# A graph network's source strips are built once and stored, and its node products run without a stage

## The chip, the cores and the metric

The kernel runs on one core of one Trainium2 chip, as one launch. Its time is the device time of that core in microseconds. PE is TensorE, DVE is VectorE, ACT is ScalarE, POOL is GpSimd, SP is SyncE, which issues most transfers.

## What is computed

Four graph layers on 6250 nodes of 64 features and 200,000 edges. Ahead of each stands a layer norm with a relu, and its result is added to x:

```
h = max(layernorm(x), 0);  x = x + L0(h)   # graph convolution, twice
h = max(layernorm(x), 0);  x = x + L1(h)   # attention over a node's incoming edges
h = max(layernorm(x), 0);  x = x + L2(h)   # directed SAGE, twice
h = max(layernorm(x), 0);  x = x + L3(h)   # edge-gated network
# L1
edges = h[src] @ We + We_b
logit = mish(edges @ Ws + Ws_b + h[dst] @ Wr + Wr_b) @ Wa + Wa_b
w = exp(logit - segment_max(logit, dst)[dst]);  w = w / segment_sum(w, dst)[dst]
out = segment_sum(w * edges, dst)
# L2, one of its two convolutions
out = h @ w_self + b + 0.5 * mean_in(h) @ w_s2d + 0.5 * mean_out(h) @ w_d2s
# L3
x_t = leaky_relu(h @ W1n + b1n) @ W2n + b2n
e_t = leaky_relu(edge_attr @ W1e + b1e) @ W2e + b2e
out = layernorm(h + segment_sum(x_t[src] * e_t * dp_scale, dst) * res_w) * gamma + beta
```

## The kernel before

Nodes are padded to NT = 49 blocks of P = 128. Edges are sorted by source block and destination block into 49 × 49 cells of up to 128 edges. An edge's place within its block is kept in `sloc_d` (source) and `dloc_d` (destination), one row of 6272 bf16 for each block. A row, broadcast over 128 partitions and compared with the partition's number `lane_p`, gives a one-hot strip of 128 × 6272, with which PE gathers: features of a block's nodes times the strip are the features of its edges. That comparison is called a pick here.

The stages run one after another, with a barrier between. The stages that the change touches:

- `rank`, `sort`: edge gates e_t are computed and ranked, and the edges sorted. Between other loads SP zeroes the gate table `gate_b` in pieces of 1 MB.
- `move_gates`: POOL carries gates from the order in which they were computed into `gate_b`, in 49 groups beside other stages. A group is 4 loads (L195), 4 copies of indices (L203) and 32 indirect transfers (L210), 40 instructions. The table `MOVES` says which groups belong to which stage.
- `node_product` (n1, s1, s2, n3): a product of all nodes with weights, in 7 turns of NB = 7 blocks. In a turn DVE copies the block into `hst` (L1721), PE transposes it (L1667), ACT copies the result out of PSUM into `hT` (L1697, L1698), PE multiplies (L1685; n3 has a hidden layer ahead, L1673, with DVE's L1725 behind it), DVE copies PSUM into `stage` (L1734) and from there into the tables that the next stage reads (L1744); for n1 and n3 SP also stores the stage to DRAM. Turns don't overlap: there is one `hT` and one `ps_x`. n1 makes three tables, s1 and s2 one, n3 one.
- `l1_attend`, the attention's first half: 49 blocks of 7 chunks. Picks of sources and destinations (L2484), gathers on PE (L2539, L2545), mish on ACT and DVE, and the logits of each edge. SP loads the rows of block J+2 into one of three buffers (L2408) and stores the logits (L2416). The groups of moves from `MOVES["attend"]` run on POOL beside it.
- `l1_peaks`: logits are transposed into a table in SBUF, [source, destination] of blocks.
- `l1_gather`, the second half: again 49 blocks of U = 7 chunks, for each destination block. The number of a block is known ahead for the first 13 and the last 12, the 24 between run in a loop of 2 turns of 12. Sources' strip: SP's row_s (L2789), DVE's pick_s (L2819), gather on PE (L2942), weights and scaling on ACT (L2978, L2989, L2992), remainder on DVE (L2867: the bf16 remainder of a message, whose low half POOL's L3019 makes), scatter on PE (L2953). Destinations' strip, for the segment maximum: dst_row on SP (L2793), pick_d (L2824) in the single buffer `row_d`, and spread_of on PE (L2929: 49 small products). Maxima: ends_of on PE (L2917: 49 small products), peaks_of on DVE (L2839 to L2847), shift_of on DVE (L2856, L2861), expo on ACT (L2978). hots_of (L2832) makes the one-hot strips of destinations for the scatter, two blocks ahead. All of this for block J+1 or J+2 is threaded between the chunks of block J by the number u of the chunk. Quoted from `step` on DVE, where a remainder stands in each chunk:

```
if more:
    if u == 1:
        peaks_of(i, J + 1)
    if u == 2:
        pick_d(i, J + 1)
    if u == 4:
        shift_of(i, J + 1)
    if u == 5:
        pick_s(i, J + 1)
```

- `sweep` 2 to 5: h times the adjacency, 49 strips through a ring of buffers (L1405, L1410).
- `l3_blocks`, the last network: 49 blocks of 7 chunks, pick (L3179), gather (L3237), product with the gates (L3204), remainder (L3195) and POOL's low half (L3286), scatter (L3252). SP loads the rows (L3143) and the gates (L3150).

## Time and profile before

| | us |
|---|---|
| runs, median of 3 (lowest, highest) | 6662.7 (6661.37, 6663.45) |
| profiled execution, its own time | 6669.7 |
| its span | 6668.1 |
| PE, DVE busy in the span | 4859.2 (73%), 3907.1 (59%) |
| POOL, ACT busy | 3167.6 (48%), 2088.3 (31%) |
| mean of TensorE's granted clock | 0.826 of full |

An engine's busy share is a mean over stages that each have another limit, so it doesn't tell what a change in one stage is worth. The stages lie in the span as follows: first half of the attention 2362 to 3246 us, second half 3320 to 4383, the sweeps of the third layer with their node products 4423 to 5618, n3 5651 to 5759, the last network 5762 to 6618. The node product n1 stands at 2276 to 2358.

### The profile page before, as it was taken

The page shows a single profiled execution, that of the slowest core. Times are in us where ns is not written, and L with a number is a line of the kernel's source. Part 1 is how long each engine was busy: PE and PEld are TensorE (multiplying, and loading weights), DVE is VectorE, ACT ScalarE, POOL GpSimd, SP SyncE. Part 2 cuts the span into 40 slices and gives each one's busy share as a digit, 9 for nine tenths or more (in the row PEclk, how much of TensorE's full clock was granted, in tenths as well). Part 3 has the DMA queues.
Part 4 walks back from the last instruction along what each step waited for, and adds up shares of the span by engine and source line. Part 5 has one row for each costly group of instructions (what it writes and reads, how often), then busy time and mean ns, then how long its engine had stood idle before and what let it go on. Part 6 is the DMA issues. An engine that isn't in the chain of part 4 may idle for free. (4 is left out here: it accounts for less than half of the span.)

```text
span 6668.1 us, 149829 instructions
## 1 busy us (share of the span) xinstructions
PE 4859.2 (73%) x58935; PEld 3380.5 (51%) x58935; DVE 3907.1 (59%) x4081; ACT 2088.3 (31%) x5585; POOL 3167.6 (48%) x2864
## 2 busy tenths in 40 slices
PE   1556777775879668888477877749896997577765
PEld 1444666665434334444277767634443543366664
DVE  6778988888110366666687667940002002588887
ACT  0222236775000068888565445620000000000000
POOL 0000008885647167750166555727563663166664
PEclk8667988887889689999777777869996988587787
DMA  5996446775979466655143333419994986255553
GB/s 172 316 312 220 165 146 262 279 285 226 328 258 365 138 218 226 229 215 184 71 185 149 137 136 137 176 61 364 329 338 166 363 321 223 84 190 190 189 185 127
DMA packets 538289, 1444.34 MB, mean 217 GB/s; under 512 B 83014, under 2 KB 400648, under 8 KB 477576
## 3 DMA queue, kind: packets, MB, share of 16 engines
q1 hardware_dynamic: 445322, 1283.50, 53.8%
q0 software_dynamic: 65856, 102.87, 4.6%
q10 hardware_dynamic: 26656, 51.39, 2.1%
q8 instruction: 348, 5.70, 0.3%
q14 instruction: 107, 0.88, 0.0%
HBM read 1084.81 MB, written 352.74 MB: 216 GB/s over the span
## 5 line engine op out<-in xcount | busy, mean ns | idle before, releaser
L210 POOL DMA_INDIRECT gate_b<-mv_rows,mv_idx x1568 | 1768.4, 1128 | 520.0 <-issue 478.1
L1405 PE MATMUL ps_h<-ring,h 128*128 128x512 bf16 (+1 forms) x4116 | 863.3, 363 | 182.5 <-DMA ring<-adjT_s 147.4
L3019 POOL TENSOR_TENSOR g_msg<-g_msg 128x455 f32<-128x455 f32 x343 | 599.1, 1752 | 394.0 <-DVE g_msg L2867 394.0
L1405 PEld LDWEIGHTS ps_h<-ring,h 128*128 128x128 bf16 x4116 | 387.8, 100 | 625.3 <-issue 264.3
L2989 ACT ACTIVATE g_msg<-g_psg,g_expw 128x64 f32<-128x64 f32 x2401 | 533.1, 349 | 469.5 <-PE g_psg L2942 437.3
L3286 POOL TENSOR_TENSOR q_msg<-q_msg 128x448 f32<-128x448 f32 x343 | 478.8, 1401 | 322.2 <-DVE q_msg L3195 322.2
L1455 DVE COPY high<-ps_h 128x512 f32<-128x512 f32 x42 | 29.1, 692 | 996.7 <-PE ps_l L1410 996.7
L1444 ACT COPY low<-ps_l 128x448 f32<-128x448 f32 x42 | 22.4, 532 | 1597.8 <-PE ps_l L1410 1597.8
L1410 PE MATMUL ps_l<-ring,h 128*64 128x448 bf16 x4116 | 445.7, 356 | 0.0
L840 POOL IOTA f_spare_i<- 128x8 int32 x1 | 0.1, 134 | 915.7 <-POOLq L106 915.7
L2867 DVE TENSOR_TENSOR g_msg<-g_msg 128x455 f32<-128x455 f32 x343 | 356.9, 1051 | 106.4 <-ACT g_msg L2992 105.7
L2942 PE MATMUL g_psg<-h,g_rows 128*128 128x64 bf16 x7203 | 315.7, 206 | 76.6 <-DVE g_rows L2819 71.1
L3237 PE MATMUL q_psg<-h,q_rows 128*128 128x64 bf16 x7203 | 320.6, 207 | 68.6 <-DVE q_rows L3179 68.6
L3237 PEld LDWEIGHTS q_psg<-h,q_rows 128*128 128x128 bf16 x7203 | 308.1, 108 | 83.3 <-issue 40.0
L2942 PEld LDWEIGHTS g_psg<-h,g_rows 128*128 128x128 bf16 x7203 | 299.3, 107 | 91.2 <-DVE g_rows L2819 80.3
L195 POOL DMA_DIRECT2D mv_rows<-gate_d x196 | 112.9, 576 | 484.5 <-issue 388.1
L980 ACT ACTIVATE m_strip<-m_ps 128x896 bf16<-128x896 f32 x343 | 309.1, 928 | 69.6 <-PE m_ps L955 67.8
L2555 PE MATMUL b_psl<-b_work,b_wa 128*14 128x512 f32 (+1 forms) x686 | 326.9, 559 | 2.6 <-DVE b_work L2491 2.6
L1410 PEld LDWEIGHTS ps_l<-ring,h 128*64 128x64 bf16 x4116 | 208.0, 109 | 222.1 <-issue 110.7
L2491 DVE SCALAR_TENSOR_TENSOR b_work<-b_work,b_psz 128x512 f32<-128x512 f32 (+1 forms) x343 | 215.9, 630 | 168.9 <-ACT b_work L2603 167.8
L3275 ACT COPY q_outs<-q_pso 128x192 f32<-128x192 f32 x49 | 15.7, 320 | 850.7 <-PE q_pso L3252 850.7
L3195 DVE TENSOR_TENSOR q_msg<-q_msg 128x448 f32<-128x448 f32 x343 | 276.4, 806 | 0.0
(389 smaller groups left out, 10603.4 us busy)
## 6 DMA issues: line engine op xcount, KB each, us to landing
ring<-adjT_s SPq DMA_DIRECT2D x196, 1568.0 KB
ring<-adj_s SPq DMA_DIRECT2D x98, 1568.0 KB
adj_s<-m_strip SPq DMA_DIRECT2D x49, 1568.0 KB
adjT_s<-m_strip SPq DMA_DIRECT2D x49, 1568.0 KB
g_rows<-sloc_d SPq DMA_DIRECT2D x49, 1568.0 KB, 7.5
g_rowd<-dloc_d SPq DMA_DIRECT2D x49, 1568.0 KB, 6.7
q_rows<-sloc_d SPq DMA_DIRECT2D x49, 1568.0 KB, 6.6
q_gates<-gate_b SPq DMA_DIRECT2D x343, 224.0 KB, 2.7
```

The costliest lines, as they stand in the source:

```text
L210: nc.gpsimd.indirect_dma_start(gate_b, bass.IndirectOffsetOnAxis(ap=mv_idx[:, b, k:k + 1], axis=0), mv_rows[:, b, k * D:(k + 1) * D], None ...
L980: nc.scalar.activation(unit_of(j, u), rows, ACT.Copy, accum_out=part).then_inc(act_out, 1)
L1405: nc.tensor.matmul(sums(ps_h[:, bank, h], h), h3[:, k, 0:P], moving(t, h), start=k == 0, stop=k == NT - 1)
L1410: mm = nc.tensor.matmul(into, h3[:, k, P:P + D], side(t, h), start=k == 0, stop=k == NT - 1)
L2555: nc.tensor.matmul(ps_l[:, J % 2, 0:w], wa[:, u, :], work[:, ring(J, u), 0:w], start=u == 0, stop=u == U - 1, skip_group_check=True).then_ ...
L2867: nc.vector.tensor_tensor(msg[:, b, 1, :], msg[:, b, 0, :], upper(b, 0), ALU.subtract).then_inc(rest, 1)
L2942: mm = nc.tensor.matmul(ps_g[:, b, k * D:(k + 1) * D], rows_s[:, J % 2, n * P:(n + 1) * P], h3[:, n, part * D:(part + 1) * D], start=part ...
L2989: nc.scalar.activation(msg[:, b, 0, k * C1:k * C1 + D], ps_g[:, b, k * D:(k + 1) * D], ACT.Copy, scale=expw[:, J % 2, n:n + 1])
L3019: nc.gpsimd.tensor_tensor(msg[:, b, 2, :], msg[:, b, 1, :], upper(b, 1), ALU.subtract).then_inc(last, 1)
L3195: nc.vector.tensor_tensor(msg[:, b, 1, :], msg[:, b, 0, :], upper(b, 0), ALU.subtract).then_inc(rest, 1)
L3237: mm = nc.tensor.matmul(ps_g[:, b, k * D:(k + 1) * D], rows[:, J % 2, n * P:(n + 1) * P], h3[:, n, part * D:(part + 1) * D], start=part == ...
L3286: nc.gpsimd.tensor_tensor(msg[:, b, 2, :], msg[:, b, 1, :], upper(b, 1), ALU.subtract).then_inc(last, 1)
```

## The change

- `MOVES`: "attend" gets 15 groups in place of 11; the four sweeps behind it 4 each in place of 5.
- The zeroing of `gate_b` is issued once per half turn instead of twice in the rank stage, and twice per turn instead of once in the sort.
- `node_product`: PE transposes straight from `h_sb`, one turn ahead of its products, into two buffers; DVE evicts PSUM straight into the tables. `stage`, `hst` and the stores to DRAM are gone (they are made in `l1_edges` and `l3_edges`, which don't run on this graph).
- `l1_attend`: SP stores each picked source strip to a new table `src_hot` in DRAM (1.57 MB a block).
- `l1_gather` and `l3_blocks` load their source strip from `src_hot`; `pick_s` and the last network's `pick` are gone.
- `l1_gather`: other places for pick_d, peaks, shift (DVE), ends, spread (PE) and expo (ACT). The logits table is [destination, source].

```
-MOVES = {... "attend": (18, 29), "sweep2": (29, 34), "sweep3": (34, 39), "sweep4": (39, 44), "sweep5": (44, 49)}
+MOVES = {... "attend": (18, 33), "sweep2": (33, 37), "sweep3": (37, 41), "sweep4": (41, 45), "sweep5": (45, 49)}
...                       # rank: SP
-                        for z in range(2):
-                            zero(sp, zero_gate, (i * 4 + (2 * b + z)) * ZW)
+                        zero(sp, zero_gate, (i * 2 + b) * ZW)
...                       # node_product: PE
+                    def turn(i):
+                        if i >= 2:
+                            pe.wait_ge(moved, 2 * (i - 1))
                         for j in range(NB):
-                            tr = nc.tensor.transpose(ps_x[:, j // 4, ...], hst[:, j, :], ident[:])
+                            tr = nc.tensor.transpose(ps_x[:, i % 2, j // 4, ...], h_sb[:, i * NB + j, :], ident[:])
                         tr.then_inc(turned, 1)
...
+                    for i in range(NBLK):
+                        if i + 1 < NBLK:
+                            turn(i + 1)
+                        product(i)
...                       # node_product: DVE
-                        for b in range(banks):
-                            ct.did(nc.vector.tensor_copy(stage[...], ps_m[...]))
-                        for cols, keep_in in local:
-                            nc.vector.tensor_copy(keep_in[:, nodes, :], stage[:, :, cols]).then_inc(sw_chain, 1)
+                        for n, table in enumerate(into):
+                            for kept, rows in pieces(n, table, i):
+                                if hidden:
+                                    last = nc.vector.tensor_add(kept, rows, bias)
+                                else:
+                                    last = nc.vector.tensor_copy(kept, rows)
+                        last.then_inc(taken, 1)
...                       # l1_attend: SP
+                    def save(i, J):
+                        sp.wait_ge(picks, i * 30 + (5 * J + 3))
+                        sp.nop(nofuse=True)
+                        sp.dma_start(src_hot[bass.ds(block_of(i, J), 1)].rearrange("a p s -> p (a s)"), rows_s[J % 3]) \
+                            .then_inc(saved[J % 3], 16)
+
                     def step(i, J, final=False):
+                        save(i, J)
                         if J > 0:
                             sp.wait_ge(summed, chunk(i, J))
+                            sp.nop(nofuse=True)
+                            sp.wait_ge(saved[(J - 1) % 3], i * 32 + 16 * ((J - 1) // 3 + 1))
                             sp.nop(nofuse=True)
...                       # l1_gather: SP
                     def row_s(i, J):
-                        line = sloc_d[bass.ds(number(i, J), 1)].rearrange("a s p -> a (s p)")
-                        sp.dma_start(rows_s[:, J % 2, :], line.to_broadcast([P, NT * P])).then_inc(rows_in[J % 2], 16)
+                        line = src_hot[bass.ds(number(i, J), 1)].rearrange("a p s -> p (a s)")
+                        sp.dma_start(rows_s[:, J % 2, :], line).then_inc(rows_in[J % 2], 16)
...                       # l1_gather: DVE
                                 if u == 1:
+                                    pick_d(i, J + 1)
+                                if u == 2:
                                     peaks_of(i, J + 1)
-                                if u == 2:
-                                    pick_d(i, J + 1)
-                                if u == 4:
+                                if u == 5:
                                     shift_of(i, J + 1)
-                                if u == 5:
-                                    pick_s(i, J + 1)
...                       # l1_gather: PE
-                            if u == 0 and more:
+                            if u == 1 and more:
                                 ends_of(i, J + 1)
...
-                            if u == 3 and more:
+                            if u == 5 and more:
                                 spread_of(i, J + 1)
...                       # l1_gather: ACT
-                            if u == 5 and more:
+                            if u == 6 and more:
                                 expo(i, J + 1)
...                       # l3_blocks: SP as row_s above; DVE:
                                 if u == 4:
                                     spread(i, J + 1, slice(12, NT2 // GP), J == 0)
-                                    pick(i, J + 1)
...                       # PE, both stages
-                            pe.wait_ge(picks_s, number(i, J, 1))
+                            pe.wait_ge(rows_in[J % 2], i * 96 + (16 * (J // 2) + 16))
```

DVE's order in one block of the second half (each row a line of the code, an operation and its tile; `g_msg` is the remainder, `g_rowd` pick_d, `g_rows` pick_s, `g_best` to `g_most` the peaks, `g_shift` the shift, `h_all` and `g_hot` strips of hots), before:

```order
L2867 TENSOR_TENSOR g_msg<-g_msg 128x455
L2824 TENSOR_SCALAR g_rowd<-g_rowd,lane_p 128x6272
L2867 TENSOR_TENSOR g_msg<-g_msg 128x455
L2832 TENSOR_TENSOR h_all<-g_iota,ids 128x3072
L2867 TENSOR_TENSOR g_msg<-g_msg 128x455
L2856 TENSOR_REDUCE g_best<-g_psm 128x49
L2861 TENSOR_TENSOR g_shift<-ends_c,g_best 128x49
L2867 TENSOR_TENSOR g_msg<-g_msg 128x455
L2819 TENSOR_SCALAR g_rows<-g_rows,lane_p 128x6272
L2867 TENSOR_TENSOR g_msg<-g_msg 128x455
L2832 TENSOR_TENSOR h_all<-g_iota,ids 128x3328
```

and now, from pick_d on (lines are 2 higher):

```order
L2826 TENSOR_SCALAR g_rowd<-g_rowd,lane_p 128x6272
L2869 TENSOR_TENSOR g_msg<-g_msg 128x455
L2841 TENSOR_REDUCE g_best<-g_psm 128x49
L2842 TENSOR_SCALAR g_lack<-g_psm 128x49
L2843 TENSOR_TENSOR g_best<-g_best,g_lack 128x49
L2846 TENSOR_REDUCE g_most<-g_best 128x1
L2849 TENSOR_TENSOR g_most<-g_most 128x1 x2
L2869 TENSOR_TENSOR g_msg<-g_msg 128x455
L2834 TENSOR_TENSOR h_all<-g_iota,ids 128x3072
L2869 TENSOR_TENSOR g_msg<-g_msg 128x455 x2
L2858 TENSOR_REDUCE g_best<-g_psm 128x49
L2863 TENSOR_TENSOR g_shift<-ends_c,g_best 128x49
```

pick_d stood behind the peaks and stands ahead of them, the shift has moved by one remainder, and pick_s is gone.

PE's order in the same stage (gather `g_psg`, scatter `g_pso`, ends with `peak`, spread with `g_most`), before:

```order
L2942 MATMUL g_psg<-h,g_rows 128x64 x21
L2917 MATMUL g_psm<-peak,h_all 128x4 x49
L2953 MATMUL g_pso<-g_msg,t_all 128x195 x7
L2942 MATMUL g_psg<-h,g_rows 128x64 x21
L2953 MATMUL g_pso<-g_msg,t_all 128x195 x7
L2942 MATMUL g_psg<-h,g_rows 128x64 x21
L2953 MATMUL g_pso<-g_msg,t_all 128x195 x7
L2942 MATMUL g_psg<-h,g_rows 128x64 x21
L2953 MATMUL g_pso<-g_msg,g_hot 128x195 x7
L2929 MATMUL g_psm<-g_most,g_rowd 128x3 x49
```

and now:

```order
L2941 MATMUL g_psg<-h,g_rows 128x64 x21
L2916 MATMUL g_psm<-peak,h_all 128x4 x49
L2952 MATMUL g_pso<-g_msg,t_all 128x195 x7
L2941 MATMUL g_psg<-h,g_rows 128x64 x21
L2952 MATMUL g_pso<-g_msg,t_all 128x195 x7
L2941 MATMUL g_psg<-h,g_rows 128x64 x21
L2952 MATMUL g_pso<-g_msg,g_hot 128x195 x7
L2941 MATMUL g_psg<-h,g_rows 128x64 x21
L2952 MATMUL g_pso<-g_msg,g_hot 128x195 x7
L2941 MATMUL g_psg<-h,g_rows 128x64 x21
L2952 MATMUL g_pso<-g_msg,g_hot 128x195 x7
L2928 MATMUL g_psm<-g_most,g_rowd 128x3 x49
```

The ends stood behind a block's first gather and stand behind its second; between ends and spread there were three further gathers and are four.

PE's order in n1 (transposes `ps_xn`, products `ps_mn`), now:

```order
L1661 MATMUL ps_xn<-ident,h_all 64x128 x7
L1856 MATMUL ps_mn<-ws,weT 65x64
L1661 MATMUL ps_xn<-ident,h_all 64x128 x7
L1680 MATMUL ps_mn<-wcatn,hTn 128x192 x7
L1661 MATMUL ps_xn<-ident,h_all 64x128 x7
L1680 MATMUL ps_mn<-wcatn,hTn 128x192 x7
```

Before, each turn's transposes stood right ahead of its own products; now two transposes are issued before the first product.

## Rows read from the trace of the kernel before

**Rows 1.** Table by stretch: length, then busy time and instructions of each engine, granted clock, share and rate of transfers
```profile
2276.00:2358.00 82.00, 45.65 (x147) 37.86 (x147) 26.28 (x57) 6.67 (x14) 0.00 (x0) 0.50 0.21 52
2362.00:3246.00 884.00, 761.20 (x9800) 365.68 (x9800) 558.42 (x940) 759.32 (x1425) 438.41 (x442) 0.97 0.57 207
2450.00:2940.00 490.00, 436.78 (x5665) 209.37 (x5664) 310.70 (x538) 432.53 (x820) 367.82 (x381) 0.99 0.63 228
3320.00:4383.00 1063.00, 811.54 (x14406) 731.00 (x14406) 819.16 (x935) 564.41 (x2842) 652.59 (x441) 0.77 0.39 150
4423.00:4479.00 56.00, 34.48 (x147) 28.92 (x147) 10.29 (x22) 6.68 (x14) 0.00 (x0) 0.50 0.00 0
4492.00:4750.00 258.00, 243.88 (x1666) 124.37 (x1664) 17.43 (x35) 3.73 (x7) 165.82 (x196) 0.96 0.93 336
5651.00:5759.00 108.00, 57.96 (x175) 37.15 (x175) 26.34 (x50) 13.52 (x28) 0.00 (x0) 0.50 0.07 14
5762.00:6618.00 856.00, 590.53 (x9604) 535.27 (x9604) 751.12 (x839) 15.67 (x49) 524.76 (x440) 0.79 0.55 184
```

**Rows 2.** Timeline of an unrolled block, second half: start, us, engine, line, tiles, idle before
```profile
3517.27 0.25 ACT L2978 ACTIVATE g_expw<-g_shift 128x49 f32<-128x49 f32 x1
...
3524.49 0.30 DVE L2839 TENSOR_REDUCE g_best<-g_psm 128x49 f32<-128x147 f32 x1
...
3525.97 0.77 DVE L2847 TENSOR_TENSOR g_most<-g_most 128x1 f32<-128x1 f32 x2
...
3528.70 1.85 DVE L2824 TENSOR_SCALAR g_rowd<-g_rowd,lane_p 128x6272 bf16<-128x6272 bf16 x1
...
3530.65 1.36 PE L2929 MATMUL g_psm<-g_most,g_rowd 128*128 128x3 bf16 x49
...
3531.76 1.74 DVE L2832 TENSOR_TENSOR h_all<-g_iota,ids 128x3072 bf16<-128x3072 bf16 x1
...
3534.37 0.82 PE L2953 MATMUL g_pso<-g_msg,t_all 128*128 128x195 bf16 x7 [0.46 <-POOL g_msg L3019]
...
3535.99 0.24 ACT L2978 ACTIVATE g_expw<-g_shift 128x49 f32<-128x49 f32 x1
```

**Rows 3.** Timeline of a block in the loop, second half
```profile
3740.94 0.25 ACT L2978 ACTIVATE g_expw<-g_shift 128x49 f32<-128x49 f32 x1
...
3746.45 6.53 PE L2917 MATMUL g_psm<-peak,h_all 128*128 x49 [2.10 <-DVE h_all L2832]
...
3753.01 0.31 DVE L2839 TENSOR_REDUCE g_best<-g_psm 128x49 f32<-128x147 f32 x1 [4.76 <-PE g_psm L2917]
...
3757.05 0.63 DVE L2867 TENSOR_TENSOR g_msg<-g_msg 128x455 f32<-128x455 f32 x1 [2.61 <-ACT g_msg L2992]
...
3764.89 0.24 ACT L2978 ACTIVATE g_expw<-g_shift 128x49 f32<-128x49 f32 x1
```

**Rows 4.** Groups by line, DVE: busy us, mean ns of one, idle before
```profile
L2867 DVE TENSOR_TENSOR g_msg<-g_msg 128x455 f32<-128x455 f32 x343 | 356.9, 1051 | 106.4 <-ACT g_msg L2992 105.7 <-issue 0.8
```

**Rows 5.** Transfers: KB each, median us to landing; then the gates' loads, 6100 to 6200
```profile
g_rowd<-dloc_d SPq DMA_DIRECT2D x49, 1568.0 KB, 6.7
...
DMA to landing us min/median/max: 2.4/2.7/6.8
```

**Rows 6.** Timeline of the node products n1 and n3
```profile
2279.41 4.85 PE L1685 MATMUL ps_mn<-wcatn,hTn 65*128 65x192 f32 x14 [1.04 <-ACT hTn L1698]
...
2284.30 1.75 DVE L1734 COPY stagen<-ps_mn 128x384 f32<-128x384 f32 x4 [7.75 <-PE ps_mn L1685]
...
5664.74 3.25 PE L1685 MATMUL ps_mn<-w2nn,act_hn 128*128 128x64 f32 x14 [2.26 <-DVE act_hn L1725]
```

**Rows 7.** Timeline of one block of the last network
```profile
6168.72 2.45 POOL L3286 TENSOR_TENSOR q_msg<-q_msg 128x448 f32<-128x448 f32 x1 [0.63 <-DVE q_msg L3195]
...
6170.31 2.52 DVE L3179 TENSOR_SCALAR q_rows<-q_rows,lane_p 128x6272 bf16<-128x6272 bf16 x1
...
6179.88 0.63 DVE L3204 TENSOR_TENSOR q_msg<-q_psg,q_gates 128x448 f32<-128x448 f32 x1 [1.14 <-PE q_psg L3237]
```

More of the change, by code:

```diff
@@ L1715, in _ @@
                     dve.wait_ge(wl, loads[0])
-                    def turn(i, first):
-                        nodes = bass.ds(i * NB, NB)
-                        if not first:
-                            dve.wait_ge(turned, i)
-                        nc.vector.tensor_copy(hst[:], h_sb[:, nodes, :]).then_inc(copied, 1)
+                    ct = Steps(dve, chain)
+                    for i in range(NBLK):
                         if hidden:
-                            dve.wait_ge(hid_out, i * 2 + 2)
+                            dve.wait_ge(hid_out, 2 * i + 2)
+                            if i:
+                                dve.wait_ge(made, i)
                             for half in range(2):
@@ L2367, in l1_attend @@
             rows_in = [sem(f"b_rows{b}") for b in range(3)]
+            saved = [sem(f"b_saved{b}") for b in range(3)]
             stored = [sem(f"b_store{b}") for b in range(2)]
@@ L2452, in _ @@
                         sp.wait_ge(stored[b], 48 * (25 - b))
+                    for b in range(3):
+                        sp.wait_ge(saved[b], 16 * len(range(b, NT, 3)))
                 @block.gpsimd
@@ L2893, in _ @@
                     pick_d(0, 0)
-                    pick_s(0, 0)
                     peaks_of(0, 0)
@@ L3112, in l3_blocks @@
             ps_o = c.enter_context(nc.psum_tensor("q_pso", [P, 2, 512], F32))
-            pl, pieces, picks, hots, gath, prod, rest, last, scat, outed, summed = (
-                sem(f"q_{n}") for n in ("pool", "pieces", "picks", "hots", "gathered", "product", "rest", "last", "scattered", "outed",
+            pl, pieces, hots, gath, prod, rest, last, scat, outed, summed = (
+                sem(f"q_{n}") for n in ("pool", "pieces", "hots", "gathered", "product", "rest", "last", "scattered", "outed",
                                         "summed"))
```

172 lines of the change are left out of this document (80 added, 92 removed).

## The prediction, made before the run

> **What bounds the kernel now.** I read the table of engines by stretch first [rows 1]: it shows which stage has which limit. The attention's first half (one representative stretch, 2450 to 2940) has ACT busy 432.5 and PE 436.8 of 490 us, with the transfers at 228 GB/s, share 0.63. Its second half (3320 to 4383) has no engine over 819 of 1063 us: it is bound by a chain through several. A sweep (4492 to 4750) has PE busy 243.9 of 258 with transfers at share 0.93 and 336 GB/s. The four node products have PE busy about half of the time, at the granted clock 0.50, which is 1.2 GHz. The last network (5762 to 6618) has DVE busy 751.1 of 856.
>
> Then I read the timeline of single blocks of the second half. There are 49: 25 unrolled (13 ahead of the loop, 12 behind), 24 in the loop. An unrolled one takes 18.72 us, from one `expo` (L2978) to the next, 3517.27 to 3535.99 [rows 2]; one in the loop 23.95, 3740.94 to 3764.89 [rows 3]. The reader should see why: in the loop the 49 small products of `ends_of` (L2917) take 6.53 us, DVE's L2839 waits 4.76 us for them, and the next remainder another 2.61.
>
> **Second half of the attention.** Per block it loses `pick_s`, a comparison over 128x6272 bf16 that equals `pick_d` in form (1.85 us, [rows 2]), and its chain is re-ordered: pick_d one place earlier, peaks and spread later. There is one buffer for the destination row, and SP loads it only after the spread has read the last one. So a new cycle has to be added up:
> - row landing 6.7 [rows 5]; pick_d 1.85; one remainder 1.05 (mean of 343, [rows 4]); peaks 3524.49 to 3526.74, 2.25; one remainder 1.05; from the hots' start 3531.76 to the end of the scatter at 3535.19, 3.43; spread 1.36 [rows 2]. Sum 17.7, against 18.72: −1.0 × 25 = −25. If only DVE's work counted, a block would fall by pick_s and some 0.5 us of waits, to 16.4; if the landing is later by 1 us, nothing is gained.
> - in the loop the cycle through `ends_of`: 6.53; then scatter, gather and scale up to the remainder at 3757.05, counted from 3752.98, 4.07 [rows 3]; 1.05; 3.43; spread 1.36; five pieces on PE between spread and the next ends (gather, scatter, gather, scatter, gather) at 0.82, 4.1. Sum 20.5; I take 21.2, 0.7 more, since the pieces in this sum are rows at the full clock, and the stage's granted clock is 0.77 [rows 1]. That is −2.75 × 24 = −66, which I round with the first term to −90. From both sides: −5 (both cycles late by a microsecond or more) to −160 (16.4, and 19.7 in the loop).
>
> The load of the source strip replaces a broadcast of one row, at the same size; SP issues it most of a block ahead of its use, 18 us against a landing like the destination row's 6.7 [rows 5]. I cost it at nothing; it is covered by some ten microseconds of other blocks' work, and would cost the excess if that went. The logits by block make `shift_of`'s read contiguous and ACT's few copies ahead strided; I leave both at nothing, within 20 us.
>
> **Last network.** DVE is the limit, so 49 picks (L3179, 2.52 us, [rows 7]) come off the path. Behind them DVE waits 1.14 us for PE in the same block [rows 7], and PE itself stood behind the pick. So the price lies between 1.85 (the same form undisturbed, [rows 2]) and 2.52 + 1.14 = 3.66: −91 to −179. I take 2.8, the pick itself and a quarter of the wait: **−137**. What could hold it back is the gate load behind the strip's: it lands up to 6.8 us after issue [rows 5], which is 2.8 chunks of the 2.4 us that a seventh of a 17 us block is.
>
> The pick's row is longer than 1.85 because GpSimd's L3286 still ran until 6171.17 [rows 7]: 0.86 of waiting, then 1.66 of work. The Trainium skill (SBUF — State Buffer, "SBUF: two separate sides") says that VectorE and GpSimd hold a shared port pair exclusively, for a whole instruction. By that rule the 0.86 isn't freed but handed to the next operation with two SBUF inputs, and the term would be some 2.3 × 49 = 113, not 137.
>
> **Node products.** A turn now has transposes (1.67 us on PE, from 45.65/7 less 4.85, [rows 1, 6]), ACT's copies, products, DVE's copies out of PSUM into a stage and from there into tables, one behind another, 7 turns each. After, transposes run ahead of the last turn's products, in two buffers, with the stage gone; the stores of the tables to DRAM go too, and nothing here waited for them.
> - n1: products 4.85, then DVE's evictions stand between two turns: 1.75 for four copies of 384 now [rows 6], 2.2 for the six strided ones, and 0.1. 7.15 × 7 + 1.7 at the start = 52 against 82: −30. At the full clock 4.7 a turn: −47. I take −34.
> - s1, s2: evictions hide beside transposes, so PE's 34.48 us [rows 1] count: 36 of 56 with the start, −20; at full clock half of that, −37. I take −25 each, −50.
> - n3: PE 57.96/7 = 8.28 a turn [rows 1] and the 2.26 of waiting for act_h [rows 6], which stays: 10.5 × 7 + 7 (weights' landing and start) = 81 of 108: −27. At full clock 6.4 a turn, −56. I take −36.
> Together **−120**, between −97 (all low) and −177 (all high). I stay near the low end, because n1 and n3 keep a hole in each turn, and today's turns never left 0.50.
>
> **First half of the attention.** It gets 49 stores of 1.57 MB and four more groups of gate moves (15 for 11), which come out of sweeps. Now 228 GB/s, moves included; a block, 200 of the 9,800 products, takes 17.3 us (5,665 in 490), so the stores add 1.57 MB in 17.3 us, 91: 319 GB/s, under a sweep's 336 [rows 1]. On SP's queue a block has 3.14 MB of rows and 1.57 of strip, 14 us of 17.3 at 336. POOL: 381 instructions in 490 us are 9.5 groups of 40, 51.5 us each, 15 take 772 of 884. What stands behind the new waits on SP are the rows of block J+2 and the stores of logits; picks need the rows two blocks later. So it should fit, barely: **+5**, from 0 to +40.
>
> **Sweeps** 2 to 5 lose one group of moves in five. PE is busy 243.9 of 258 and POOL 165.8 [rows 1]; what PE is idle is mostly its first load: **−3** (0 to −12). **Zeroing** moves 26 stores of 1 MB from the rank stage to the sort, where DVE's work covers it in both: 0. With the sort's cover gone it would cost 26 MB at 336 GB/s, +77; I count −10 to +15.
>
> **Sum**: −90 − 137 − 120 + 5 − 3 = −345 against the profiled execution, 6669.7 us: 6324.7. That execution is 7.0 above the runs' median, so I predict 6318. About 0.2% is what measuring this kernel can tell from no change.
>
> **Rivals**
> - *The forecast's case* (0.60): 6240 to 6380.
> - *A: the destination row sets the cycle* (0.15). Single-buffered, reloaded after a later spread, needed by an earlier pick: the cycle above of 17.7 leaves 1 us only. For it: the strip's load is issued in the same block, and a landing behind it is later than 6.7. Against: 6.7 is the median with such a load there already [rows 5]. With nothing gained in the whole stage: 6408.
> - *B: PE's clock rises* (0.12). In the products and in the last network, PE's holes get smaller; its granted clock is 0.50 and 0.79 now [rows 1]. With all products at full clock 57 us more, 6261; with the last network's wait gone as well, 42 more, 6219. The Trainium skill (TensorE: Matmul & The Clock Gate, "What's actually happening") says that the throttled state is the default and that activity releases it. The rows bear it out so far as the sweeps, with PE busy 95%, have 0.96, and products, busy 55 to 62%, have 0.50.
> - *C: transfers bind the first half* (0.09). A block moves 228 × 17.3 = 3.94 MB, and 1.57 more; if strips stored beside indirect moves get 290 GB/s instead of a sweep's 336, a block takes 19.0: +1.7 × 49 − 5 = 78, 6396.
> - *D: slower than before* (0.03). One mechanism: SP's `save` stands ahead of the rows of J+2, each waits for the last save, and the picks come late in all 49 blocks. It decides when a block grows by 345/49 = 7.0, to 24.3 us, which is 5.51 MB at under 227 GB/s: the strips would have to add nothing to today's rate. At 25 us a block: 6318 + 7.7 × 49 − 5 = 6690. Against: share 0.63 leaves over a third of the engines' time.
> - *Nothing gained* (0.01): picks replaced by an equal wait for the strips; it needs landings of 17 us.
>
> **The numbers.** The forecast is the likeliest case's, 6318. The range 6230 to 6430 takes in A, most of C and the near part of B; what it leaves out is D, the far parts of B and C, and a little of the forecast's own case, under 2 in 10 together. All cases but D and the last are faster by far more than 0.2%: 0.96; within 0.2% 0.01; slower 0.03.
>
> **What would show it.** Second half: DVE's waits on L2826 (for the destination row), 17.7 and about 21 us a block from one expo to the next; a wait of several microseconds there is rival A. Last network: 14.3 us a block; DVE busy 12.8 of it. Products: about 52, 31, 31, 72 us, and their granted clock. First half: 17.3 us a block, no wait of L2484 for its rows. Wrong makes it above all a clock at another level in the products or the last network, and the destination row landing later than 6.7.

## The result and the profile after

| | before | changed |
|---|---|---|
| runs, median (lowest to highest), us | 6662.4 (6661.4 to 6663.5) | 6266.1 (6252.9 to 6275.0) |
| ratio to before, 95% interval | | 0.940 (0.939 to 0.942) |
| profiled execution, its span | 6669.7, 6668.1 | 6263.5, 6261.8 |
| mean granted clock | 0.826 | 0.855 |

The change is worth 396 us between medians, where 345 were forecast; 6266 lies inside the range. It is a miss of 52 us in size (61 between the profiled executions, 6263.5 where 6324.7 was added up), most of it from two terms. The table of engines by stretch of the changed kernel, in the order of [rows 1] (n1, first half, second half, s1, a sweep, n3, last network; columns as there):

```profile
2268.00:2324.00 56.00, 44.71 (x149) 38.99 (x149) 15.15 (x45) 6.68 (x14) 0.00 (x0) 0.50 0.01 1
2325.00:3200.00 875.00, 759.30 (x9800) 366.23 (x9800) 562.52 (x940) 759.31 (x1425) 592.66 (x602) 0.97 0.83 309
3273.00:4203.00 930.00, 800.60 (x14406) 740.48 (x14406) 662.76 (x887) 563.92 (x2842) 518.67 (x442) 0.78 0.46 172
4243.00:4277.00 34.00, 31.31 (x147) 29.08 (x147) 5.93 (x8) 6.68 (x14) 0.00 (x0) 0.50 0.00 1
4290.00:4550.00 260.00, 243.37 (x1666) 124.67 (x1664) 17.30 (x35) 3.73 (x7) 132.88 (x157) 0.95 0.91 329
5433.00:5508.00 75.00, 54.59 (x175) 37.24 (x175) 17.19 (x29) 13.53 (x28) 0.00 (x0) 0.50 0.01 2
5509.00:6208.00 699.00, 475.62 (x9604) 443.86 (x9604) 643.81 (x790) 15.46 (x49) 534.03 (x440) 0.96 0.64 225
```

| term | forecast | measured in the two traces |
|---|---|---|
| second half of the attention | −90 | −133 (1063 to 930) |
| last network | −137 | −156 (856 to 699) |
| node products, gaps to their neighbours included | −120 | −114 (n1 −35, s1 −22, s2 −22, n3 −35) |
| first half | +5 | −9 (884 to 874) |
| sweeps 2 to 5 | −3 | +5 |
| all else | 0 | +1 |

The products kept the granted clock 0.50, and fell as PE's and DVE's work at that level says. In the last network the clock went from 0.79 [rows 1] to 0.96, and DVE lost 107 us of work but 156 us of time.

An unrolled block of the second half, in the timeline of the changed kernel (start, us, engine, line, tiles, idle before). L2826 is pick_d, L2841 to L2849 the peaks, L2834 the hots, L2928 the spread, L2800 the issue of the next destination row:

```profile
3450.93 1.85 DVE L2826 TENSOR_SCALAR g_rowd<-g_rowd,lane_p 128x6272 bf16<-128x6272 bf16 x1 [1.51 <-DMA g_rowd<-dloc_d]
...
3453.24 0.31 DVE L2841 TENSOR_REDUCE g_best<-g_psm 128x49 f32<-128x147 f32 x1
...
3454.76 0.36 DVE L2849 TENSOR_TENSOR g_most<-g_most 128x1 f32<-128x1 f32 x2
...
3455.57 1.75 DVE L2834 TENSOR_TENSOR g_hot<-g_iota,ids 128x3072 bf16<-128x3072 bf16 x1
...
3459.30 1.49 PE L2928 MATMUL g_psm<-g_most,g_rowd 128*128 128x3 bf16 x49
...
3460.87 0.33 SPq L2800 DMA_DIRECT2D g_rowd<-dloc_d  x1
...
3467.44 2.31 DVE L2826 TENSOR_SCALAR g_rowd<-g_rowd,lane_p 128x6272 bf16<-128x6272 bf16 x1 [0.43 <-DMA g_rowd<-dloc_d]
```

This is the cycle that the prediction added up, pick to pick: 1.85, then 0.46 to the peaks, 1.88, 0.45 to the hots, 3.73 to the spread, 1.49, 0.08 to the issue, and 6.57 to the next pick, which waits for the landing. Together 16.5. The block ahead of it took 18.0, with 2.20 for the pick and 7.67 from issue to the next pick; the unrolled blocks average 17.1. DVE waits for that landing 48 times:

```profile
L2826 DVE TENSOR_SCALAR g_rowd<-g_rowd,lane_p 128x6272 bf16<-128x6272 bf16 x49 | 99.2, 2024 | 77.6 <-DMA g_rowd<-dloc_d 77.6
```

A block in the loop, same kernel, same columns (L2869 is the remainder, L2916 the ends):

```profile
3684.10 0.63 DVE L2869 TENSOR_TENSOR g_msg<-g_msg 128x455 f32<-128x455 f32 x1 [2.10 <-ACT g_msg L2991]
...
3684.65 1.75 DVE L2834 TENSOR_TENSOR g_hot<-g_iota,ids 128x3072 bf16<-128x3072 bf16 x1
...
3688.11 1.37 PE L2928 MATMUL g_psm<-g_most,g_rowd 128*128 128x3 bf16 x49
...
3692.91 6.55 PE L2916 MATMUL g_psm<-peak,g_hot 128*128 x49 [0.28 <-DVE g_hot L2834]
...
3696.60 1.85 DVE L2826 TENSOR_SCALAR g_rowd<-g_rowd,lane_p 128x6272 bf16<-128x6272 bf16 x1 [1.90 <-DMA g_rowd<-dloc_d]
```

Here the cycle runs from the end of one block's ends (3680.01) to the end of the next one's (3699.46), 19.45 us, against 23.95 in [rows 3]. The ends' 6.55 are a third of it. The wait for the destination row, 1.90, lies beside them, and the earlier spread below shows that it costs nothing here. So the two kinds of block have different cycles, and different remedies.

### The profile page after: what moved, and what is told of

It reads as the page before. It is cut to its first block and busy times, and to the rows that moved or that the text cites. A ratio compares the mean times of both kernels' runs of the same rounds, so it can differ in the third digit from the quotient of the medians.

```text
span 6261.8 us, 149363 instructions
## 1 busy us (share of the span) xinstructions
PE 4717.4 (75%) x58935; PEld 3294.4 (53%) x58935; DVE 3616.6 (58%) x3920; ACT 2090.1 (33%) x5585; POOL 3076.3 (49%) x2864
## 5 line engine op out<-in xcount | busy, mean ns | idle before, releaser
L3018 POOL TENSOR_TENSOR g_msg<-g_msg 128x455 f32<-128x455 f32 x343 | 470.4, 1378 | 395.1 <-DVE g_msg L2869 395.0
L2869 DVE TENSOR_TENSOR g_msg<-g_msg 128x455 f32<-128x455 f32 x343 | 299.6, 886 | 100.2 <-ACT g_msg L2991 95.7
L3188 DVE TENSOR_TENSOR q_msg<-q_msg 128x448 f32<-128x448 f32 x343 | 293.7, 857 | 0.0
L3228 PE MATMUL q_psg<-h,q_rows 128*128 128x64 bf16 x7203 | 272.2, 195 | 20.1 <-DVE q_iota L3173 20.1
L3228 PEld LDWEIGHTS q_psg<-h,q_rows 128*128 128x128 bf16 x7203 | 259.1, 99 | 21.2 <-DVE q_iota L3173 20.3
L926 DVE CAST m_strip<-m_ps 128x896 bf16<-128x896 f32 x196 | 209.8, 1088 | 74.4 <-PE m_ps L960 65.7
```

The source lines that it names most:

```text
L2869: nc.vector.tensor_tensor(msg[:, b, 1, :], msg[:, b, 0, :], upper(b, 0), ALU.subtract).then_inc(rest, 1)
L3018: nc.gpsimd.tensor_tensor(msg[:, b, 2, :], msg[:, b, 1, :], upper(b, 1), ALU.subtract).then_inc(last, 1)
L3188: nc.vector.tensor_tensor(msg[:, b, 1, :], msg[:, b, 0, :], upper(b, 0), ALU.subtract).then_inc(rest, 1)
L3228: mm = nc.tensor.matmul(ps_g[:, b, k * D:(k + 1) * D], rows[:, J % 2, n * P:(n + 1) * P], h3[:, n, part * D:(part + 1) * D], start=part == ...
```

## The experiments

All ratios are to the kernel before, with 95% intervals; the changed kernel has 0.940 (0.939 to 0.942).

**The second half's order put back.** Is the gain the pick's or the order's?

```
-                                if u == 1:
-                                    pick_d(i, J + 1)
-                                if u == 2:
-                                    peaks_of(i, J + 1)
-                                if u == 5:
+                                if u == 1:
+                                    peaks_of(i, J + 1)
+                                if u == 2:
+                                    pick_d(i, J + 1)
+                                if u == 4:
                                     shift_of(i, J + 1)
...      # PE: ends at u == 0, spread at u == 3; ACT: expo at u == 5
```

> The changed kernel with the second half's threading put back to the places of before (peaks at chunk 1, pick of the destinations at 2, shift at 4, ends behind the first gather, spread behind the fourth, exponentials at 5); pick_s stays gone. Theory 1 (each block is one cycle of dependences, and the new order makes the unrolled block a cycle over the destination row's landing): the row's load gets two chunks more slack, its wait on the pick goes to about nothing, but pick and peaks stand behind one another ahead of the spread, as before: unrolled blocks 17.5 to 18.5 us where the new order has 17.0, looped ones 21 to 22 where it has 19.5, stage 970 to 990 against 930, kernel +40 to +60. Theory 2 (the stage follows DVE's work, and the removed pick did it all): stage within 10 us of 930, kernel the same.

Measured 0.945 (0.943 to 0.947), 6300 us. The second half, by stretch:

```profile
3272.00:4252.00 980.00, 796.79 (x14406) 728.76 (x14406) 734.68 (x887) 557.68 (x2842) 597.53 (x442) 0.80 0.43 163
```

It takes 979 us. So 84 us are there without the order, and the order gave 49. The 84 are called the pick's here; this run also keeps the strip's load from DRAM and the [destination, source] table, whose own parts no run separates. The kernel is 34 us slower than the changed one, where at least 40 was expected: in its profile s1 took 12 us less and the sweeps 11, and the edit touches neither. Looped blocks are 22.2 us, just above the 21 to 22 of theory 1, and 19.5 in the new order. But unrolled blocks are 16.9 in the old order, where I expected 17.5 to 18.5, against 17.1: there the order gives nothing, and what they gained on 18.7 came with the pick's removal. The order's 49 us are 65 in the 24 looped blocks (2.7 each) less 16 elsewhere, 10 of these at the starts: the first two blocks take 19.8 and 17.8 us for 15.1 and 15.2, and the loop's restart 28.1 for 25.1.

**Spread one chunk earlier.** Is it the destination row that binds the unrolled blocks?

```
-                            if u == 5 and more:
+                            if u == 4 and more:
                                 spread_of(i, J + 1)
```

> The changed kernel with spread_of on PE one chunk earlier (behind the fifth gather instead of the sixth), so that SP reloads the destination row one chunk earlier. Theory 1 (destination row's cycle binds the unrolled blocks alone): the 77.6 us that DVE's pick of the destinations waits for its row fall under 20; unrolled blocks fall from 17.0 to 15.5 to 16.3, looped blocks stay at 19.5 since their cycle goes through the ends' 6.55 us; stage -15 to -40. Theory 2 (the row's wait is slack, the pace comes from DVE, ACT and the clock): the wait moves to another line, stage within 8 us of 930.

Measured 0.931 (0.930 to 0.933), 6206 us. The stage, and what the trace says of the tile `g_rowd` (time and times that its engine sat idle for the landing; 77.6 and 48 in the changed kernel):

```profile
3273.00:4161.00 888.00, 776.53 (x14406) 715.21 (x14406) 720.30 (x887) 564.12 (x2842) 583.77 (x442) 0.83 0.48 180
```

```profile
  DMA g_rowd<-dloc_d: 24.0, 21
```

887 us, −43. Unrolled blocks go from 17.1 to 15.5, looped ones stay at 19.4. Theory 1 stands, with 24 us of the wait left where I said under 20, and 43 us where I said 15 to 40. Of the kernel's 60 us some 14 more lie in the sweeps, which the edit doesn't touch.

**A tile of its own for a block's peaks.** Is it the ends' run-time addresses that bind the looped blocks?

```
+                    def take(i, J):                                   # on ACT, at chunk 0
...
+                        mine = peak[:].rearrange("p (s d) a -> p d s a", d=NT)[:, bass.ds(number(i, J), 1)]
+                        nc.scalar.copy(own[:, J % 2].unsqueeze(1), mine).then_inc(owned, 1)
...
-                            rows = own[:, bass.ds(number(i, J), 1), n, :].rearrange("p d a -> p (d a)")
-                            mm = nc.tensor.matmul(tops[:, n, :], hot[J % 3][:, n // GP, :, n % GP], rows, ...)
+                            mm = nc.tensor.matmul(tops[:, n, :], hot[J % 3][:, n // GP, :, n % GP], own[:, J % 2, n, :], ...)
...      # PE waits for `owned` ahead of them
```

> The changed kernel with ACT copying the block's 49 x 4 peaks into a small tile of its own each block, so that the 49 products of ends_of read fixed addresses in the loop too. Theory 1: ends 6.55 -> about 1.4 us in the looped blocks, which then have the unrolled ones' cycle: 19.5 -> 17.0 to 17.3, x 24 = -53 to -60 us. Theory 2 (loops cost by themselves, in other instructions too): the looped blocks stay above 18.5, under -25 us.

Measured 0.928 (0.926 to 0.930), 6187 us. The stage by stretch, and the ends of a block in the loop:

```profile
3268.00:4132.00 864.00, 682.99 (x14406) 653.00 (x14406) 662.93 (x887) 573.95 (x2891) 521.62 (x442) 0.81 0.50 185
```

```profile
3700.62 1.37 PE L2917 MATMUL g_psm<-g_own,t_all 128*128 128x4 bf16 x49 [0.81 <-ACT g_own L2984]
```

6.55 us have become 1.37. The stage is 863, −67; looped blocks take 17.0, like the unrolled. Theory 1 stands; it had −53 to −60, and the 7 us beyond are the block at the loop's restart, 21.2 for 28.1. Within a block the loop cost nothing here but its 49 computed addresses.

**A spare pick in the last network.** What was the pick there worth, and through what? DVE makes the same comparison on a tile that nobody uses; PE doesn't wait for it.

```
                                 if u == 4:
                                     spread(i, J + 1, slice(12, NT2 // GP), J == 0)
...
+                                    nc.vector.tensor_scalar(spare[:], spare[:], lane_p[:, 0:1], None, ALU.is_equal).then_inc(idle, 1)
```

> The changed kernel with a comparison of the same size on a spare tile at the pick's old place in the last network; PE does not wait for it. It does no part of the result. Theory 1 (the last network is bound by DVE's work; the higher granted clock came from PE no longer standing behind the pick): +1.9 to +2.5 us a block, +90 to +125 in all, granted clock of the stage stays at 0.90 or more, DVE's waits for PE under 55 us. Rival (the clock fell with the length of the block, whoever makes it long): +140 to +155, clock back near 0.79, DVE's waits for PE back near 100 us.

Measured 0.959 (0.957 to 0.961), 6399 us: +133 on the changed kernel's runs. The stage is back at 854 us, before the change 856, though the strip still comes from DRAM. By stretch, then the timeline of a block:

```profile
5500.00:6353.00 853.00, 577.05 (x9604) 533.15 (x9604) 750.06 (x839) 15.47 (x49) 523.14 (x439) 0.79 0.54 185
```

```profile
5905.60 2.52 DVE L3208 TENSOR_SCALAR q_spare<-q_spare,lane_p 128x6272 bf16<-128x6272 bf16 x1
...
5910.31 1.30 PE L3248 MATMUL q_pso<-q_msg,t_all 128*128 128x192 bf16 x7 [2.40 <-POOL q_msg L3282]
...
5912.77 0.62 DVE L3199 TENSOR_TENSOR q_msg<-q_psg,q_gates 128x448 f32<-128x448 f32 x1 [0.90 <-PE q_psg L3233]
...
5915.18 0.63 DVE L3199 TENSOR_TENSOR q_msg<-q_psg,q_gates 128x448 f32<-128x448 f32 x1 [1.14 <-PE q_psg L3233]
```

My theory falls, the rival holds. The kernel's +133 lies between the two ranges (up to 125, from 140), but the stage grew by 155, its clock is back at 0.79, and DVE waits 96.9 us for PE in it. PE does not wait for this pick, and still DVE waits 0.90 and 1.14 us in this block. While DVE compares, no remainder is made, so POOL and then PE stand for 2.40 us. The pieces behind that take 1.30 us in place of 0.77, and DVE waits for them. The wait of PE for the pick, on which I had put the clock, was not needed for it.

**The same, with PE kept at work in the gaps.** Is it the clock that makes DVE wait?

```
                         for u in range(U):
                             gather(i, J, u)
+                            for k in range({6: 26, 0: 38}.get(u, 0)):
+                                nc.tensor.matmul(ps_d[:, 0:P], identb[:], identb[:], start=True, stop=True)
```

> The kernel with the spare comparison in the last network (stage 854 us, granted clock 0.79, DVE's waits for PE 97 us), and PE given products of a constant matrix by itself in the two gaps that the comparison leaves it: 38 (about 2.2 us) behind a block's first gather and 26 (1.5 us) behind its last; results unused. DVE's work is the same. Theory 1 (the gap in PE's work lets its clock fall, and the slow pieces behind it are the second half of the pick's price): granted clock back to 0.93 or more, DVE's waits for PE back to about 50 us, stage 854 -> 800 to 825. Rival (DVE's waits come from the dependences, not the clock): waits stay near 97 us or grow, stage 850 to 880.

Measured 0.961 (0.959 to 0.962), 6407 us, no faster. By stretch, and a block:

```profile
5503.00:6355.00 852.00, 656.65 (x12740) 621.20 (x12740) 754.73 (x839) 15.63 (x49) 530.02 (x441) 0.96 0.54 187
```

```profile
5909.30 2.52 DVE L3209 TENSOR_SCALAR q_spare<-q_spare,lane_p 128x6272 bf16<-128x6272 bf16 x1
...
5911.45 2.29 PE L3257 MATMUL q_psd<-identb 128*128 128x128 bf16 x38
...
5917.86 0.62 DVE L3200 TENSOR_TENSOR q_msg<-q_psg,q_gates 128x448 f32<-128x448 f32 x1 [1.00 <-PE q_psg L3234]
```

The clock is at 0.96 as wanted, and the stage is 852 us. DVE's waits for PE are 79 us, between theory 1's 50 and the rival's 97. By the total the rival has won; the single blocks say more. Three of four now take 15.9 to 17.2 us, most often 15.9, where the spare pick alone gives 17.1 in each. The fourth, behind the loop's restart, takes mostly 19.4 to 20.7 and gives it all back. It was no longer than the others without the 128 added instructions a block on PE. One of them, in the trace:

```profile
5946.86 1.30 PE L3234 MATMUL q_psg<-h,q_rows 128*128 128x64 bf16 x21 [2.34 <-issue]
5947.97 3.20 PE L3257 MATMUL q_psd<-identb 128*128 128x128 bf16 x38
...
5952.52 0.62 DVE L3200 TENSOR_TENSOR q_msg<-q_psg,q_gates 128x448 f32<-128x448 f32 x1 [3.08 <-PE q_psg L3234]
```

PE stands for 2.3 to 3.4 us ahead of the first gather at each of the 11 restarts, which it does at none of them with the spare pick alone, and DVE then waits for the gather that stands behind the 38 added products, 3.08 us here. So the added products lengthen this block; why PE stands at the restart was not tested. So a block's pick was worth 17.1 − 13.75 = 3.3 us: 1.15 by the clock (17.05 to 15.9), and 2.2 by the rest (15.9 to the changed kernel's 13.75). The 1.15 is read from the blocks away from the restart, not from the stage's total.

**The first half's part alone**, in the kernel before: 49 stores and 15 groups of moves.

```
+MOVES = {... "attend": (18, 33), "sweep2": (33, 37), ...}
...
+                        sp.dma_start(src_hot[bass.ds(block_of(i, J), 1)].rearrange("a p s -> p (a s)"), rows_s[J % 3]) \
+                            .then_inc(saved[J % 3], 16)
...      # and SP's waits for `saved`
```

> The kernel before with only the first half's part of the change: its 49 strip stores (read by nobody), their waits on SP, and the new table of gate moves (15 groups beside the first half, 4 beside each later sweep). Theory 1 (the transfers have room): first half 870 to 890 us as against 884 before and 874 in the changed kernel, at about 309 GB/s, blocks still 16.6 us; sweeps within 5 us of before each; kernel within 0.3%. Rival (the waits for the strips hold the rows back): blocks of 17.5 us or more, +45 or more.

Measured 0.9994 (0.9985 to 1.0004), 6668 us: no difference. The first half is 884 us, as before. So the stores and the moves cost nothing, but the 874 of the changed kernel don't come from them either.

**Strips stored twice.** How far away was the limit of transfers?

```
+                        sp.dma_start(src_two[bass.ds(block_of(i, J), 1)].rearrange("a p s -> p (a s)"), rows_s[J % 3]) \
+                            .then_inc(saved[J % 3], 16)
```

> The changed kernel storing each source strip twice, to two tables (the second is read by nobody). It looks for the price at which the first half becomes bound by transfers. Demand would be 309 + 87 = 396 GB/s. Theory 1 (about 340 GB/s is what this mix of broadcast loads, stores and indirect moves gets, as in the sweeps): a block's 6.9 MB take 20 us, stage +130 to +190. Rival (there is room up to 400): stage +0 to +20.

Measured 0.941 (0.939 to 0.942), 6273 us. The first half, and s1 (to which I come below):

```profile
2329.00:3227.00 898.00, 761.58 (x9800) 367.22 (x9800) 556.77 (x940) 761.75 (x1425) 595.34 (x602) 0.96 0.96 389
4263.00:4286.00 23.00, 19.09 (x147) 16.84 (x147) 5.98 (x9) 6.68 (x14) 0.00 (x0) 0.87 0.01 2
```

+23 us, not +130 to +190. Theory 1 took a sweep's 336 GB/s for a limit; it was what the sweep asked for. This stage moves 389, and 411 from 2420 to 2910, where the share reads 1.01; at that point the first 23 us are lost, 3 more than the rival's 20.

**The old table of moves**, in the changed kernel.

```
-MOVES = {... "attend": (18, 33), "sweep2": (33, 37), ...}
+MOVES = {... "attend": (18, 29), "sweep2": (29, 34), ...}
```

> The changed kernel with the old table of gate moves: 11 groups beside the first half and 5 beside each of the sweeps 2 to 5. Theory 1 (neither place is bound by them): first half within 5 us of 874, each pair of sweeps within 5 us of 517 and 519, kernel within 0.2% of the changed one. Rival (a group costs a sweep what it takes in transfers): sweeps +3 us each, kernel +10 to +15.

Measured 0.937 (0.935 to 0.939), 6252 us. It is 14 us less than the changed kernel has, and the intervals touch; a gain from the new table is not to be seen, and the rival, +10 to +15, is out. The profiled execution has 872 us for the first half and 528 and 517 for the pairs of sweeps. The 528 is 12 over the changed kernel's, so single profiles don't settle a few microseconds of a sweep.

**PE at work ahead of the node products.** Their clock stood at 0.50 although PE is busy 31.3 of 34 us in s1. In the old order's run, and in the one with doubled stores, the same s1 had 0.89 and 0.87 and took 21.4 us in place of 33.2. Can that level be had on purpose?

```
+                        for k in range(WARM[tag]):          # norm phase, PE: 280 ahead of n1 and n3, 560 ahead of s1
+                            nc.tensor.matmul(warm[:, 0:P], identb[:], identb[:], start=True, stop=True)
```

> The changed kernel with products of a constant matrix by itself on PE (bf16, 128 columns, results unused) in the three norm phases that stand ahead of n1, s1 and n3, where PE was idle; they end before the phase does. s2 has none ahead, as a control. In the changed kernel each product stage ran at a granted clock of 0.50 with PE busy up to 95%, and in one run s1 had 0.89 by itself and took 21.4 us in place of 33.2. Theory 1 (the level at the start is kept as long as PE has work close behind): s1 20 to 22 us at 0.9 or more, n1 49.5 + 3 -> 36 to 42, n3 74.5 -> 48 to 55, s2 unchanged at 33.2; sum -40 to -50. Rival (the gap of the barrier and of the weights' landing brings it back to 0.50): stages unchanged, 0.

Measured 0.938 (0.936 to 0.939), 6256 us, −10 on the changed kernel with overlapping intervals. By stretch: norm ahead of n1, n1, norm ahead of s1, s1, n3:

```profile
2247.00:2266.00 19.00, 17.51 (x272) 17.33 (x269) 18.37 (x9) 0.25 (x1) 0.00 (x0) 0.87 0.01 2
2272.00:2323.00 51.00, 42.76 (x142) 37.61 (x141) 13.59 (x44) 5.72 (x12) 0.00 (x0) 0.50 0.00 0
4207.00:4241.00 34.00, 33.14 (x560) 33.00 (x560) 32.78 (x13) 1.53 (x2) 0.00 (x0) 0.94 0.01 2
4245.00:4280.00 35.00, 31.32 (x147) 29.07 (x147) 6.05 (x9) 6.68 (x14) 0.00 (x0) 0.50 0.01 1
5435.00:5511.00 76.00, 54.19 (x175) 36.97 (x175) 17.35 (x30) 13.52 (x28) 0.00 (x0) 0.51 0.01 2
```

The clock was up and fell back: ahead of s1 PE stood idle 5.4 us, in n1 3.6 us for the weights. The rival holds in this form.

**All three together.**

> The changed kernel with the three things together: spread_of one chunk earlier, the block's peaks copied to a tile of their own, and the products ahead of n1, s1 and n3. Alone, the early spread brought the second half from 930 to 887, the tile to 863. Theory 1 (two separate cycles): looped blocks lose both, 15.5 to 16.2 us; unrolled blocks 15.7; second half 790 to 825; with the products' -45 the kernel comes to 6080 to 6120. Rival (a third limit close by, PE's 16 us of work a block at its clock of 0.78): second half 840 to 860, kernel 6130 to 6180.

Measured 0.918 (0.917 to 0.920), 6126 us. The second half:

```profile
3288.00:4089.00 801.00, 647.83 (x14406) 619.23 (x14406) 720.08 (x887) 577.32 (x2891) 582.70 (x442) 0.87 0.54 199
```

801 us where the two alone would give 930 − 43 − 67 = 820. In the looped blocks the early spread alone gave nothing (19.4 for 19.5), but together with the tile it takes them from 17.0 to 15.7. The cycle over the destination row stood there behind that of the ends, and bound as soon as the ends were short; with the tile alone DVE still waited for that row:

```profile
  DMA g_rowd<-dloc_d: 67.4, 48
```

Cutting both leaves 15.7 us a block of either kind, near DVE's 14.7 of work (720 / 49); what binds them now was not tested. The kernel is 6 us above my range of 6080 to 6120: n1 and n3 did not get the clock, only s1 did (20.6 us from its first transpose to its last product, 32.5 in the changed kernel).

**The gaps closed.** PE's extra products now reach to the end of the norm phases, and stand behind the first transposes of n1 and n3.

```
                     turn(0)
+                    if tag in ("n1", "n3"):
+                        for k in range(64 if tag == "n1" else 70):
+                            nc.tensor.matmul(ps_m[:, banks - 1, 0:P], identb[:], identb[:], start=True, stop=True)
                     pe.wait_ge(wl, loads[0])
```

> The kernel with the early spread and the tile of peaks, and PE kept at work right up to the node products: the products of a constant now reach to the end of the norm phases (in the first trial those ahead of s1 ended 5.4 us early), and in n1 and n3 a further 64 and 70 stand behind the first transposes, where PE waits 3.6 to 4 us for the weights. s2 is the control. Theory 1 (a clock once up is kept by these stages): s1 21.3 us, n1 49.5 -> 36 to 42, n3 74.5 -> 48 to 56 at granted clocks near 0.9, s2 33.2: kernel 25 to 40 us under the 6126 of the trial with all three. Rival (n1 and n3 have holes of over 2 us a turn in PE's work and fall back): s1 alone, n1 and n3 unchanged, within 5 us of 6126.

Measured 0.915 (0.913 to 0.917), 6100 us, the fastest here. n1, s1, s2, n3:

```profile
2277.00:2324.00 47.00, 37.75 (x142) 33.32 (x142) 13.60 (x44) 5.72 (x12) 0.00 (x0) 0.58 0.00 0
4107.00:4129.00 22.00, 18.16 (x156) 16.34 (x153) 5.92 (x8) 6.68 (x14) 0.00 (x0) 0.98 0.01 2
4690.00:4715.00 25.00, 21.27 (x147) 18.94 (x147) 6.11 (x9) 6.68 (x14) 0.00 (x0) 0.77 0.01 2
5271.00:5346.00 75.00, 56.96 (x245) 41.26 (x245) 17.19 (x29) 13.52 (x28) 0.00 (x0) 0.55 0.01 2
```

s1 keeps 0.98 and takes 20.6 us. Its first transposes already run at the high level, 0.93 us, where they take 1.67 or 1.68 in the ten other profiles of this node product, also in the three in which the clock rose a little later:

```profile
4108.12 0.93 PE L1669 MATMUL ps_xs<-ident,h_all 128*64 128x128 f32 x7 [0.63 <-PEq L107]
```

n1 and n3 start high (n1's first products take 2.44 us, n3's hidden layer 1.67) and are back at 4.82 and 3.19 by the third and the second turn. Between the turns PE waits: 1.38 us in n1 at the high level, for DVE's copies, and in each turn of n3 2.33 or 2.26, ahead of its products. So the rival holds for n1 and n3, theory 1 for s1. The control failed: s2 was up by itself in this profile, in no other. So the gain on the kernel with all three, 26 us between medians and 38 between the profiled executions, is mostly not the edit's: in the profiles 10 us are s2's luck, 14 lie in the two halves of the attention, which nothing here had touched, and only 5 are n1's and 1 each s1's and n3's. That 26 lies in theory 1's range for the kernel is luck.

## Why the prediction was right, and where it was not

**The cycles of the second half** were the right mechanism, and the sum was mis-sized: −133 for −90. Unrolled, 17.7 was said, 17.1 came on average. The step that failed is the remainder at 1.05 us [rows 4]. That is a mean over 343, many of them held up beside picks and hots; the two in this cycle take 0.46 and 0.45 from start to next start. In the loop 21.2 was said, 19.5 came: 0.5 for the same remainder, 0.7 of allowance for the low clock, which the five pieces didn't need, and 0.7 on those pieces (3.4 us, not 4.1). That is 1.7 × 24 = 41 us, and 0.6 × 25 = 15 in the unrolled blocks. The 56 are more than the 43 us missed, because the blocks at the starts, which the sum didn't set apart, grew: the first two take 19.8 and 17.8 us for 14.7 and 16.0 before, and the loop's restart 28.1 for 27.7.

**What I gave the order** was wrong for the unrolled blocks. I set 17.7 against 18.7 as the effect of a new cycle. The pick's removal alone brings them to 16.9, and the order has no part in it. That the cycle over the destination row binds them now was right, as the earlier spread shows. But it gave no gain either: in the old order, where DVE waits 5.2 us in all for the row, they take 16.9 as well. Rival A, the late landing, was its other side: the wait is there, 77.6 us, but the row's median landing is 6.9 us after issue (6.4 to 11.0), where [rows 5] has 6.7.

**The last network**: −156 for −137. The failed step is the term of 2.8 us, "the pick itself and a quarter of the wait". It measured 3.3 a block. With the clock held up, the pick's own part is 2.2, not 2.52, and DVE's lines in the last network say where the rest went, before and after:

```profile
L3179 DVE TENSOR_SCALAR q_rows<-q_rows,lane_p 128x6272 bf16<-128x6272 bf16 x49 | 122.7, 2504 | 0.0
L3195 DVE TENSOR_TENSOR q_msg<-q_msg 128x448 f32<-128x448 f32 x343 | 276.4, 806 | 0.0
L3188 DVE TENSOR_TENSOR q_msg<-q_msg 128x448 f32<-128x448 f32 x343 | 293.7, 857 | 0.0
```

The picks' 122.7 us are gone, and the remainders take 17.3 more, 0.35 a block: DVE's work fell by 2.2 a block, not by 2.5. The Trainium skill (SBUF — State Buffer, "SBUF: two separate sides") has VectorE and GpSimd hold one pair of ports in turn, for a whole instruction. The trace agrees in kind, since part of the pick's waiting turned up in the remainders; in size it is 0.35 of the 0.86 us that the prediction read. The 2.3 that the prediction worked out from this rule has no sum behind it: 2.8 less the whole 0.86 is 1.94, 95 us. The other 1.15 are the clock, which I had as a part of rival B at 0.12. I tied it to PE's wait for the pick; the spare pick shows that DVE's absence is enough.

**The node products**: −114 for −120. Each had been put between its two levels near the low one, and the low one it was: 30 was its price for n1, 20 for each s, 27 for n3, and 35, 22 and 35 came. So that the sum missed by 6 only is in part luck: its allowance for a higher clock, 23 us, was not used, and 17 us came that no term had. Part of them is that the first transposes no longer wait for the weights. The Trainium skill (TensorE: Matmul & The Clock Gate, "What's actually happening") says that activity releases the throttle. In these stages the rows qualify it: s1, with PE busy 92% of it, stayed at 0.50 in one profile and rose to 0.87 in another, with the same instructions.

**The first half**: the stores and moves cost nothing, as forecast, by the kernel that has them alone. Rival C is out: 411 GB/s were moved where it had 290. The 9 us gained are in the loop's restarts, of which six took 20 to 24 us a block before and 19.6 to 21.2 in the changed kernel. The same stage took 872 to 876 us in eight kernels of this study, the changed one and one with the old table of moves among them, and 883 in two others (the one with PE at work ahead of the products, and the one with all three) that have the same code in it. What makes the difference stays open.

**Sweeps**: −3 was said, +5 measured, and with the old table the profile had +15. The two pairs together take 1022 to 1040 us in the ten profiles of the changed kernel and its variants with the new table, and 1036 in the changed kernel's own. That spread covers the term, so it is neither shown nor refuted.

## What to carry to other kernels

A mean over a group of instructions is not the price of one of them in a cycle: read the very instance that stands in it, between the neighbours that it will have. When an engine's work is taken away, ask what stood still behind it; here the pick also cost 1.15 us a block through PE's clock. Where blocks run partly unrolled and partly in a loop, treat them as two kernels: each had a cycle of its own, and cutting both took 129 us off a stage that the change had already brought from 1063 to 930.

## What the runs showed of the hardware that I had not expected

- The same stage of f32 products ran at granted clock 0.50 or at 0.87 to 0.98, and took 33.2 or 20.6 to 21.4 us. Without extra work ahead s1 was up in 2 of 8 profiles of kernels with the new node product; with the work that ended 5.0 or 5.4 us early, in one of two. So 12 us of a difference between two single profiles can be this alone.
- Once up, it stayed up to the end of s1 in all four profiles that had it up, one of them with a wait of 1.17 us behind the first transposes. In s2 of the last kernel it fell again within the stage: the products of its last turn take 3.22 us where those of the turns ahead take 1.75, and PE had no wait between those turns. A wait of 3.6 us ahead of n1, one of 1.4 us in n1 and one of 2.3 in n3 went with a fall. So in the node products a wait is not shown to be the cause of a fall. In the last network PE's gaps are: filled, they leave the clock at 0.96 in place of 0.79.
- 411 GB/s were moved over 490 us, beside compute, where the sweeps' stretches have 346 at most.
- 49 small products with an address computed at run time take 6.55 us, with a fixed one 1.37.
